# An adaptive-layernorm transformer block on eight cores: part of the first loads issued from ScalarE's queue instead of SyncE's

## The chip, the cores and the metric

The kernel runs on 8 cores of one Trainium2 chip. Each core computes one batch element; the cores exchange nothing, but all of them read the same weights. The time is device microseconds of the slowest core; the median of several executions counts.

## The reference, cut to what matters

```python
mod = (silu(c) @ wmod).reshape(8, 6, 1, -1)          # c [8, 512], wmod [512, 6 * 512]
sa, ca, ga, sb, cb, gb = (mod[:, i] for i in range(6))
ga, gb = sign(ga) * max(|ga|, 0.25), sign(gb) * max(|gb|, 0.25)
h = layernorm(x) * (1 + ca) + sa                     # x [8, 512, 512]
x = x + ga * attention(h, Wq, bq, Wk, bk, Wv, bv, Wo, bo)   # 8 heads of 64
h = layernorm(x) * (1 + cb) + sb
x = x + gb * ffn(h)                                  # silu(h Wg) * (h Wu), then Wd; hidden 1408, integer weights less 128, times a scale
return x
```

## The kernel before, in words

Everything is written out by hand: each engine has one instruction list, and semaphores order the engines. Matrix products run on a high part and a low part of each float32 operand, so every weight is split after its load (`W_hi`, `W_lo`) and so is the modulated, transposed input (`hT_hi`, `hT_lo`).

The opening of the kernel is what the change touches. A core's x is 512 rows, four tiles of 128 (`xr`, ST = 4, 256 KB each). The modulation needs the vectors SA (shift) and CA (scale) first; each is a product of silu(c) with 512 columns of `wmod`, whose 512 rows come as four pieces of 128 rows (KT = 4, 256 KB each). Below, SA0 to SA3 and CA0 to CA3 are these pieces, x0 to x3 the tiles of x; each has a semaphore of its own.

- **SyncE** (SP) issues every load, in this order: the small vectors (`small`, L360), x0 to x3 (L362), SA0 to SA3 and CA0 to CA3 (L344, `load_mod_rows`). Then it waits until SA2 has landed, and goes on with the two halves of Wq, those of Wk, the columns of GA, Wv and the rest (L348, L355).
- **VectorE** (DVE) first turns tanh(c/2), which ScalarE makes, into silu(c) (L1019 to L1024), then takes the statistics of x0, x1, x2, x3 in this order (L1060), waiting for each tile, aggregates them and forms the reciprocal standard deviation with one power on GpSimd (L1379) and a Newton step. After that come the eight weighted row sums: SA0 (L1050), SA1 to SA3 (L1054), CA0 (L1050), CA1 to CA3 (L1054), each waiting for its piece.
- **ScalarE** (ACT) loads its function table, makes `c_th` (L792) and a scaled bias (L793), and normalises the four tiles into `xn` (L896) once the statistics are done.
- **TensorE** (PE) runs 84 transposes of the identity that nobody reads (`keep_warm`, L575), transposes `xn` (L580), sums the SA rows over the partitions (L466), runs 8 more idle transposes, sums the CA rows (L466), and runs 16 more. The modulated `h` is then made by ACT and DVE from PSUM, and the projections of Q and K begin (L450).
- **GpSimd** (POOL) makes `Wq_hi` from the two halves of Wq (L1529).

After the opening come V, eight units of attention (two heads of one half of the rows each), the output projection, and the feed-forward part; the last part is almost all TensorE.

Of the kernel before, what the change touches and what calls it, by code (L numbers as in the profile page):

```python
# [18 lines left out]
P = 128  # L19
CORES = 8  # L20
B, S, F = 8, 512, 512
H, D = 8, 64
HID = 1408
KT = F // P
ST = S // P
# [8 lines left out]
SA, CA, GA, SB, CB, GB = range(6)  # L34
# [30 lines left out]
def adaln_block(nc, x, cols, b_v, b_o, wmod, w_q, w_k, w_v, w_o, w_ffn, out):  # L65
    with ExitStack() as ctx:
# [11 lines left out]
        def sb(name, shape, dt=F32):  # L78
            t = nc.alloc_sbuf_tensor_at(name, shape, dt, offset=at[0])
            place_of[name] = at[0]  # L80
            at[0] += nbytes(shape)
            assert at[0] <= top, (name, at[0], top)
            return t

        def over(name, shape, dt, where):

            place_of[name] = where
            return nc.alloc_sbuf_tensor_at(name, shape, dt, offset=where)

        def sem(name):  # L90
            return ctx.enter_context(nc.semaphore(name))
# [29 lines left out]
        xr = sb("xr", [P, ST, F])  # L121
# [42 lines left out]
        wmod_st = {n: over(f"wmod_stage{n}", [P, KT, F], F32, where) for n, where in mod_places.items()}  # L164
# [40 lines left out]
        x_loaded = [sem(f"x{t}_loaded") for t in range(ST)]  # L205
        mod_row_loaded = {n: [sem(f"mod{n}_rows{k}_loaded") for k in range(KT)] for n in (SA, CA)}
# [123 lines left out]
        def wait_lo_used(engine, use):  # L330

            what, i, m = use
            if what == "up":
                engine.wait_ge(unit_ready, hidden_no(i, m) + 1)
            elif m == MT - 1:
                engine.wait_ge(y_ready, i + 1)
            else:
                engine.wait_ge(lo_used, (MT - 1) * i + m + 1)

        @block.sync  # L340
        def _(sp):
            def load_mod_rows(n):
                for k in range(KT):
                    sp.dma_start(wmod_st[n][:, k, :], wmod[k * P:(k + 1) * P, n * F:(n + 1) * F])\  # L344
                        .then_inc(mod_row_loaded[n][k], 16)

            def load_wmod(n):
                sp.dma_start(wmod_st[n][:, :, :], wmod[:, n * F:(n + 1) * F].rearrange("(k p) n -> p k n", p=P))\  # L348
                    .then_inc(wmod_loaded[n], 16)

            def load_w(n):
                view = (w_q, w_k, w_v, w_o)[n].rearrange("(k p) n -> p k n", p=P)
                for i in range(2):
                    ks = slice(i * KT // 2, (i + 1) * KT // 2)
                    sp.dma_start(w_st[n][:, ks, :], view[:, ks, :]).then_inc(w_loaded[n][i], 16)  # L355

            def load_ffn(m):
                sp.dma_start(w_raw[m][:, :, :], w_ffn[m, :, :, :]).then_inc(ffn_loaded[m], 16)

            sp.dma_start(small[:, :], cols).then_inc(small_loaded, 16)  # L360
            for t in range(ST):
                sp.dma_start(xr[:, t, :], x[t * P:(t + 1) * P, :]).then_inc(x_loaded[t], 16)  # L362
            load_mod_rows(SA)
            load_mod_rows(CA)

            sp.wait_ge(mod_row_loaded[SA][2], 16)
            load_w(0)
            load_w(1)
            load_wmod(GA)
            load_w(2)  # L370
            sp.dma_start(bv_h[:, :], b_v).then_inc(bv_loaded, 16)
            load_w(3)
            load_wmod(GB)
            sp.dma_start(bo_bc[:, :], b_o.partition_broadcast(P)).then_inc(bo_loaded, 16)
            load_ffn(0)
            load_wmod(SB)
            load_wmod(CB)

            sp.wait_ge(v_ready, ST)
            load_ffn(1)  # L380
            load_ffn(2)

            sp.wait_ge(pj_ready, 2 * PAIRS)
            sp.wait_ge(looked, 2)
            load_ffn(3)
            load_ffn(4)
            sp.wait_ge(mod_prod[SB], 1)
            load_ffn(5)
            sp.wait_ge(mod_prod[CB], 1)
            load_ffn(6)  # L390


            for p in range(PAIRS):
                sp.wait_ge(s_ready, 2 * (PAIRS + p) + 2)
                load_ffn(OVER_PAIRS + p)

            def reload(which, before):

                last = before
                for what, i, m in which:  # L400
                    if last is not None:
                        wait_lo_used(sp, last)
                    last = (what, i, m)
                    if what == "up":
                        sp.dma_start(raw_again[:, 0:2, :], w_ffn[m, :, 0:2, :]).then_inc(raw_loaded, 16)
                    else:
                        sp.dma_start(raw_again[:, 2, :], w_ffn[m, :, 2, :]).then_inc(raw_loaded, 16)

            def store_all():

                for s in range(ST):
                    if s < ST - 1:
                        sp.wait_ge(y_added, s + 1)
                    else:
                        sp.wait_ge(y_last, 1)
                    sp.dma_start(out[s * P:(s + 1) * P, :], xr[:, s, :]).then_inc(stored, 16)
                sp.wait_ge(stored, 16 * ST)

            sp.wait_ge(flag_known, 1)
            with sp.If(sp.value_load(big_flag[0:1, 0:1]) == 0):  # L420
                sp.wait_ge(flag_known, 2)
                with sp.If(sp.value_load(big_flag[0:1, 1:2]) == 0):
                    store_all()
                with sp.Else():
                    reload(LATE_LO, None)
                    store_all()
                sp.end_ifs()
            with sp.Else():
                reload(EARLY_LO, None)
                reload(LATE_LO, EARLY_LO[-1])  # L430
                store_all()
            sp.end_ifs()
# [355 lines left out]
        @block.scalar  # L788
        def _(act):

            act.wait_ge(small_loaded, 16)
            act.activation(c_th[:, :], small[:, C0:C0 + KT], ACT.Tanh, scale=0.5).then_inc(silu_step, 1)  # L792
            act.mul(bq_scaled[:, :], small[:, BQ0:BQ0 + PAIRS], QSCALE).then_inc(bq_ready, 1)  # L793
# [845 lines left out]
```

## Time and profile before

| | |
|---|---|
| time, median of 3 | 201.59 us (201.56 to 204.62) |
| profiled execution | 201.95 us, span 200.2 us on its slowest core (core 5) |
| spans of the eight cores | 198.7 to 200.2 us |
| PE, PEld busy (core 5) | 183.7 us (92%), 158.1 us (79%) |
| DVE, ACT, POOL busy (core 5) | 122.6 us (61%), 111.9 us (56%), 109.8 us (55%) |
| x tiles, time from issue to landing | median 5.3 us |
| modulation pieces, time from issue to landing | median 7.7 us |

The span runs from the first to the last instruction of a core; the execution's own time is 1.75 us longer. Busy shares are averages over the whole span and say little about the opening, in which TensorE runs transposes only to be running. Times in the rows below count from the start of the span of the core named.

### The profile page before, as it was taken

The numbers are of one execution on the slowest core, as the hardware profiler recorded it, in microseconds if no ns is written. First come the engines' busy times: TensorE is split into PE (matmuls) and PEld (weight loads), VectorE is DVE, ScalarE is ACT, GpSimd is POOL, SyncE is SP. The second block draws the span as 40 slices with busy tenths as digits, with TensorE's granted clock in tenths as the row PEclk, the third lists the DMA queues.
The fourth block names the chain that finished last, engine by engine and source line by source line (L and its number), as shares of the span: only waits on it lengthen the run. The fifth ranks groups of instructions, "written<-read, shape, count | busy, mean of one in ns | idle before, by whom it ended". The sixth has DMA issues, their size and how long they took to land.

```text
span 200.2 us, 3200 instructions; the slowest of 8 cores (198.7 to 200.2 us)
## 1 busy us (share of the span) xinstructions
PE 183.7 (92%) x1184; PEld 158.1 (79%) x1184; DVE 122.6 (61%) x221; ACT 111.9 (56%) x230; POOL 109.8 (55%) x155
## 2 busy tenths in 40 slices
PE   6998899899999979979799589999999999999991
PEld 6988677567887858856578389997999889999880
DVE  0566996935589987884788847625576214444212
ACT  3051769446698598886978857596246202544200
POOL 1021200199756879988676858677795624434220
PEclk9999999999999999999999958999999999999999
DMA  3999999993380008994150500000000011000011
GB/s 65 273 323 243 333 317 329 188 311 147 88 226 3 0 2 210 271 296 108 61 153 7 151 6 5 2 0 0 3 0 0 3 52 52 0 3 0 0 56 59
DMA packets 8562, 21.76 MB, mean 109 GB/s; under 512 B 864, under 2 KB 864, under 8 KB 8544
## 3 DMA queue, kind: packets, MB, share of 16 engines
q1 hardware_dynamic: 8544, 21.52, 37.1%
q8 instruction: 11, 0.18, 0.4%
q14 instruction: 7, 0.06, 0.1%
HBM read 20.47 MB, written 1.05 MB: 107 GB/s over the span
## 4 chain that ended last, share of the span: by engine, by line
PE 56%; DVE 16%; ACT 14%; POOL 6%; DMA 3%; issue 3%; SPq 1%; DVEq 0%; ACTq 0%
PE banks L619 18%; PE banks L450 6%; PE banks L639 5%; PE banks L638 5%; PE banks L533 5%; PE banks L503 4%; ACT square_out L850 4%; ACT pr L817 3%; DMA xr<-x 3%; PE banks L489 3%; PE banks L551 3%; ACT pt_hi L823 2%; DVE wmod_stage L1054 2%; DVE negmax L1094 2%; PE banks L515 2%
## 5 line engine op out<-in xcount | busy, mean ns | idle before, releaser
L1386 POOL TENSOR_SCALAR pr<-pr,rinv 128x512 f32<-128x512 f32 x32 | 24.0, 761 | 12.3 <-DVE rinv L1099 12.3
L619 PE MATMUL banks<-h_lo,w_ff 128*128 128x256 f32 x176 | 28.5, 283 | 0.0
L619 PE MATMUL banks<-h_hi,w_ff 128*128 128x256 f32 x176 | 28.3, 283 | 0.0
L1516 POOL TENSOR_TENSOR g_lo<-g,g_hi 128x256 fp32r<-128x256 f32 x22 | 16.3, 746 | 18.5 <-ACT g_hi L892 18.3
L1107 DVE TENSOR_TENSOR pt_lo<-banks,pt_hi 128x512 fp32r<-128x512 f32 x32 | 21.7, 685 | 7.4 <-ACT pt_hi L823 7.1
L817 ACT ACTIVATE pr<-banks,negmax 128x512 f32<-128x512 f32 x32 | 22.0, 689 | 6.1 <-DVE negmax L1094 6.0
L619 PEld LDWEIGHTS banks<-h_hi,w_ff 128*128 128x128 f32 x176 | 24.4, 192 | 0.2
L619 PEld LDWEIGHTS banks<-h_lo,w_ff 128*128 128x128 f32 x176 | 24.3, 192 | 0.2 <-POOL h_lo L1510 0.2
L1203 DVE SCALAR_TENSOR_TENSOR a_sb<-tanh_sb,banks 128x256 f32<-128x256 f32 x22 | 9.2, 419 | 21.0 <-ACT tanh_sb L886 21.0
L823 ACT ACTIVATE pt_hi<-banks 128x512 fp32r<-128x512 f32 x32 | 19.0, 597 | 4.0 <-PE banks L503 3.7
L503 PE MATMUL banks<-ident,pr 128*128 128x128 f32 x128 | 18.0, 285 | 2.8 <-POOL pr L1386 2.4
L892 ACT ACTIVATE g_hi<-g 128x256 fp32r<-128x256 f32 x22 | 9.1, 416 | 19.7 <-DVE g L1206 19.7
L503 PEld LDWEIGHTS banks<-ident,pr 128*128 128x128 f32 x128 | 14.9, 146 | 6.4 <-issue 5.2
L1094 DVE TENSOR_REDUCE negmax<-banks 128x2 f32<-128x1024 f32 x16 | 19.2, 1213 | 0.8 <-PE banks L489 0.8
L515 PE MATMUL banks<-pt_hi,v_sb 128*128 128x256 f32 x64 | 18.4, 317 | 1.3 <-DVE a L1118 1.2
L886 ACT ACTIVATE tanh_sb<-banks,sg_half 128x256 f32<-128x256 f32 x22 | 10.4, 472 | 13.7 <-PE banks L619 13.4
L639 PE MATMUL banks<-w_ff,g_lo 128*128 128x512 f32 x44 | 17.1, 390 | 0.0
L638 PE MATMUL banks<-w_ff,g_hi 128*128 128x512 f32 x44 | 17.1, 390 | 0.0
L575 PE MATMUL banks<-ident 128*128 128x128 f32 x114 | 15.4, 297 | 1.7 <-POOL ident L1374 1.7
L516 PE MATMUL banks<-pt_lo,v_sb 128*128 128x256 f32 x64 | 16.7, 292 | 0.0
L1500 POOL TENSOR_SCALAR w_ff<-w_raw 128x1536 fp32r<-128x1536 int32 x11 | 16.2, 1481 | 0.0
L850 ACT ACTIVATE square_out<-w_raw 128x1536 bf16<-128x1536 int32 x11 | 16.2, 1472 | 0.0
(139 smaller groups left out, 380.2 us busy)
## 6 DMA issues: line engine op xcount, KB each, us to landing
w_raw<-w_ffn SPq DMA_DIRECT2D x11, 768.0 KB, 8.2
wmod_stage<-wmod SPq DMA_DIRECT2D x4, 1024.0 KB, 17.7
wmod_stage<-wmod SPq DMA_DIRECT2D x8, 256.0 KB, 7.7
xr<-x SPq DMA_DIRECT2D x4, 256.0 KB, 5.3
w_stage<-w_q SPq DMA_DIRECT2D x2, 512.0 KB, 8.1
w_stage<-w_k SPq DMA_DIRECT2D x2, 512.0 KB, 10.9
w_stage<-w_v SPq DMA_DIRECT2D x2, 512.0 KB, 14.5
w_stage<-w_o SPq DMA_DIRECT2D x2, 512.0 KB, 12.7
```

The costliest lines, as they stand in the source:

```text
L503: mm = pe.transpose(TB[n % 2][:, j * HALF + st * P:j * HALF + (st + 1) * P], pr[:, u % 2, 2 * st + w, js], ident[:, :])
L515: pe.matmul(PVB[:, 0:HALF], lhs, pt_hi[:, w, j, :], start=(j == 0), stop=False)
L516: mm = pe.matmul(PVB[:, 0:HALF], lhs, pt_lo[:, w, j, :], start=False, stop=(j == KT - 1))
L619: mm = pe.matmul(bank[:, j * HALF:(j + 1) * HALF], lhs, rhs, start=(n == 0), stop=(n == KT * parts - 1))
L638: pe.matmul(Y[s], g_hi[:, m, cs], w_ff[m][:, 2, :], start=(m == 0), stop=False)
L639: mm = pe.matmul(Y[s], g_lo[:, m, cs], w_ff[m][:, 2, :], start=False, stop=last and not general)
L817: act.activation(pr[:, u % 2, n, :], SC[n], ACT.Exp, bias=negmax[:, u % 2, n:n + 1], scale=1.0, accum_out=ssum[:, u % 2, n:n + 1]).then_in ...
L823: act.activation(pt_hi[:, w, 2 * jj:2 * jj + 2, :], TB[n % 2].rearrange("p (j s) -> p j s", s=HALF), ACT.Copy).then_inc(pt_hi_done, 1)
L850: act.activation(square_out[m >= 2][:, :, :], w_raw[m][:, :, :], ACT.Square, accum_out=squares[:, m:m + 1]).then_inc(looked, 1)
L1094: dve.tensor_reduce(negmax[:, u % 2, 2 * st:2 * st + 2], psum[:, 2 * st:2 * st + 2, :], AXX, ALU.max, negate=True).then_inc(max_done, 1)
L1107: dve.tensor_tensor(pt_lo[:, w, js, :].rearrange(flat), TB[n % 2], pt_hi[:, w, js, :].bitcast(F32).rearrange(flat), ALU.subtract)\
L1386: pool.tensor_scalar(row_, row_, rinv[:, u % 2, n:n + 1], 1.0, ALU.mult, ALU.mult)\
```

## The change

Two of the four tiles of x (x1 and x3) and the four pieces of CA are issued by ScalarE, as the first six instructions of its list; SyncE keeps the small vectors, x0, x2 and the pieces of SA. Nothing else moves: the waits, the order of the arithmetic and SyncE's wait for SA2 are as they were.

```diff
         @block.sync
-            def load_mod_rows(n):
-                for k in range(KT):
-                    sp.dma_start(wmod_st[n][:, k, :], wmod[k * P:(k + 1) * P, n * F:(n + 1) * F])\
-                        .then_inc(mod_row_loaded[n][k], 16)
...
             sp.dma_start(small[:, :], cols).then_inc(small_loaded, 16)
-            for t in range(ST):
+            for t in (0, 2):
                 sp.dma_start(xr[:, t, :], x[t * P:(t + 1) * P, :]).then_inc(x_loaded[t], 16)
-            load_mod_rows(SA)
-            load_mod_rows(CA)
+            for k in range(KT):
+                sp.dma_start(wmod_st[SA][:, k, :], wmod[k * P:(k + 1) * P, SA * F:(SA + 1) * F])\
+                    .then_inc(mod_row_loaded[SA][k], 16)
 
             sp.wait_ge(mod_row_loaded[SA][2], 16)
             load_w(0)
...
         @block.scalar
+            for t in (1, 3):
+                act.dma_start(xr[:, t, :], x[t * P:(t + 1) * P, :]).then_inc(x_loaded[t], 16)
+            for k in range(KT):
+                act.dma_start(wmod_st[CA][:, k, :], wmod[k * P:(k + 1) * P, CA * F:(CA + 1) * F])\
+                    .then_inc(mod_row_loaded[CA][k], 16)
             act.wait_ge(small_loaded, 16)
             act.activation(c_th[:, :], small[:, C0:C0 + KT], ACT.Tanh, scale=0.5).then_inc(silu_step, 1)
```

SyncE's list before, from its start (`wmod_stage0` is SA, `wmod_stage1` is CA; the line numbers are those of the kernel before):

```order
L360 DMA small_52<-cols 128x38
L362 DMA xr_76<-x 128x512 x4
L344 DMA wmod_stage0_105<-wmod 128x512 x4
L344 DMA wmod_stage1_106<-wmod 128x512 x4
L355 DMA w_stage0_99<-w_q 128x2x512 x2
L355 DMA w_stage1_100<-w_k 128x2x512 x2
```

SyncE's list now, from its start (line numbers of the changed kernel):

```order
L355 DMA small_52<-cols 128x38
L357 DMA xr_76<-x 128x512 x2
L359 DMA wmod_stage0_105<-wmod 128x512 x4
L350 DMA w_stage0_99<-w_q 128x2x512 x2
L350 DMA w_stage1_100<-w_k 128x2x512 x2
```

Two x tiles and the four CA pieces are gone, so that Wq now stands directly behind the SA pieces (and behind the wait for the third of them).

ScalarE's list before, from its start:

```order
L792 ACT_TABLE_LOAD
L792 ACTIVATE c_th_54<-small_52 128x4
L793 ACTIVATE bq_scaled_56<-small_52 128x4
L896 ACTIVATE xn_104<-xr_76,shift_68,rstd_66 128x512 x4
L900 ACTIVATE modc_59<-banks,ones_50 128x4
```

ScalarE's list now, from its start:

```order
L788 DMA xr_76<-x 128x512 x2
L790 DMA wmod_stage1_106<-wmod 128x512 x4
L793 ACT_TABLE_LOAD
L793 ACTIVATE c_th_54<-small_52 128x4
L794 ACTIVATE bq_scaled_56<-small_52 128x4
L897 ACTIVATE xn_104<-xr_76,shift_68,rstd_66 128x512 x4
```

The six DMA issues stand ahead of the table load and of `c_th`, on which VectorE's first instructions wait.

## Rows read from the trace of the kernel before

**Rows 1.** The page, chain that ended last: its share of the span by engine.
```profile
PE 56%; DVE 16%; ACT 14%; POOL 6%; DMA 3%; issue 3%; SPq 1%; DVEq 0%; ACTq 0%
```

**Rows 2.** The chain of waits, core 5: start us, us, what.
```profile
2.57 6.53 DMA xr<-x
...
14.59 0.75 DVE wmod_stage L1054
```

**Rows 3.** Timeline of DVE, core 5: start, us, operation, idle before and releaser.
```profile
3.27 0.16 DVE L1024 SCALAR_TENSOR_TENSOR sgu_half<-small 128x11 f32<-128x11 f32 x1
5.56 0.69 DVE L1060 BATCH_NORM_STATS2 stats<-xr 128x6 f32<-128x512 f32 x1 [2.12 <-DMA xr<-x]
6.90 1.29 DVE L1060 BATCH_NORM_STATS2 stats<-xr 128x6 f32<-128x512 f32 x2 [0.65 <-DMA xr<-x]
9.13 0.69 DVE L1060 BATCH_NORM_STATS2 stats<-xr 128x6 f32<-128x512 f32 x1 [0.94 <-DMA xr<-x]
...
12.27 0.49 DVE L1050 TENSOR_SCALAR wmod_stage<-wmod_stage,c_silu 128x512 f32<-128x512 f32 x1
```

**Rows 4.** Timeline of PE, core 5.
```profile
1.70 11.34 PE L575 MATMUL banks<-ident 128*128 128x128 f32 x84 [1.70 <-POOL ident L1374]
13.24 0.66 PE L580 MATMUL banks<-ident,xn 128*128 128x128 f32 x4 [0.21 <-ACT xn L896]
...
18.36 1.10 PE L466 MATMUL banks<-ones,wmod_stage 128*128 128x64 f32 x8 [0.62 <-DVE wmod_stage L1054]
```

**Rows 5.** Timeline of SyncE's issues: x, SA3, CA1, CA3, Wq on core 5.
```profile
1.18 1.82 SPq L362 DMA_DIRECT2D xr<-x  x4
...
4.73 0.58 SPq L344 DMA_DIRECT2D wmod_stage<-wmod  x1
...
5.88 0.43 SPq L344 DMA_DIRECT2D wmod_stage<-wmod  x1
...
6.87 0.76 SPq L344 DMA_DIRECT2D wmod_stage<-wmod  x1
...
11.66 0.90 SPq L355 DMA_DIRECT2D w_stage<-w_q  x2
```

**Rows 6.** DMA issues of SA3, CA1, CA3 (core 5): KB, us to landing.
```profile
wmod_stage<-wmod SPq DMA_DIRECT2D x1, 256.0 KB, 7.5
...
wmod_stage<-wmod SPq DMA_DIRECT2D x1, 256.0 KB, 7.9
...
wmod_stage<-wmod SPq DMA_DIRECT2D x1, 256.0 KB, 9.0
```

**Rows 7.** Windows, core 5: PE, PEld, DVE, ACT, POOL busy; PEclk, DMA share, GB/s.
```profile
3.00:4.00 1.00, 1.00 (x7) 1.00 (x6) 0.40 (x4) 0.00 (x0) 0.00 (x0) 1.00 0.49 27
```

**Rows 8.** Timeline of SyncE, core 2: the issue of CA3.
```profile
7.03 0.65 SPq L344 DMA_DIRECT2D wmod_stage<-wmod  x1
```

**Rows 9.** DMA issue of CA3 on core 2: KB, us to landing.
```profile
wmod_stage<-wmod SPq DMA_DIRECT2D x1, 256.0 KB, 8.8
```

**Rows 10.** The chain of waits, core 2: the product with SA3.
```profile
14.13 0.75 DVE wmod_stage L1054
```

**Rows 11.** The cores: span and mean granted TensorE clock.
```profile
core 0: 198.7 us, clock 1.000
...
core 2: 199.9 us, clock 0.983
```

**Rows 12.** Timeline of ACT, core 5.
```profile
0.72 1.28 ACT L792 ACT_TABLE_LOAD   x1 [0.72 <-PEq L1631]
2.69 0.20 ACT L792 ACTIVATE c_th<-small 128x4 f32<-128x4 f32 x1 [0.68 <-DMA small<-cols]
```

**Rows 13.** Timeline of POOL, core 5: the second half of Wq.
```profile
21.02 1.04 POOL L1529 TENSOR_SCALAR Wq_hi<-w_stage 128x1024 fp32r<-128x1024 f32 x1 [0.90 <-DMA w_stage<-w_q]
```

**Rows 14.** Timeline of PE, later: core 5, then core 0.
```profile
116.02 1.94 PE L569 MATMUL banks<-ident,xn 128*128 128x128 f32 x8 [2.68 <-DVE xn L1168]
...
115.89 1.06 PE L569 MATMUL banks<-ident,xn 128*128 128x128 f32 x8 [2.68 <-DVE xn L1168]
```

## The prediction, made before the changed kernel had run

> **What bounds the kernel now.** I read the chain that ended last, first. DMA has 3% of it [rows 1], and that is one piece, the wait for the last tile of x: 6.53 us up to 9.1 [rows 2], 3.3% of the span. No other transfer ends a wait on the chain, so whatever the change does it does in the first 19 us, and a shift there is carried to the end by engines that wait for one another.
>
> The timeline of VectorE comes next. It takes the statistics of each tile as it lands: x0 at 5.56 us, x1 and x2 from 6.90, x3 at 9.13 [rows 3]. The last of them ends at 9.82, and 2.45 us later, at 12.27, the eight row products begin, SA0 first [rows 3]. They run without a gap: SA3 starts at 14.59 [rows 2], and right behind the last CA product, at 18.36, TensorE sums the CA rows after waiting 0.62 us for it [rows 4]. From SA3's start to that sum it is 3.77 us of arithmetic and handover. So VectorE is the bound from 9.1 to 18.4, fed by x at its start; the pieces of SA and CA land ahead of their use. How far ahead is in the issues: SA3 is issued at 4.73 and lands 7.5 us later, at 12.23; CA1 at 5.88 + 7.9 = 13.78; CA3 at 6.87 + 9.0 = 15.87 [rows 5, 6]. SA3 has 2.4 us to spare.
>
> **The change, part by part.** *Issue.* SyncE needs 1.82 us to issue four tiles [rows 5], 0.46 us each. Now x1 can go out at 0.72, when ScalarE is ready [rows 12], instead of x0 at 1.18: the stream may start up to 0.46 us sooner. It may also start no sooner: between 3 and 4 us only 27 GB/s moved [rows 7], although all of x had been issued by 3.0, so the issue isn't what the first bytes wait for. Bounds 0 and 0.46; I take 0.2, nearer to the row with the stall.
>
> *Order of arrival, the main term.* Before, the twelve transfers of 256 KB stood in one queue and landed in the order of their use: x, SA, CA. Now two queues of six are open together, and no row shows two queues at once. Three orders are possible: the two alternate, or one of them is served ahead of the other. No row prefers one, so I take alternation: x0 with x1, x2 with x3, SA0 with CA0, and so on, each pair complete when the second of two transfers landed before.
> - x2 and x3 then land together at about 9.13, and two statistics remain instead of one: 1.29 us [rows 3] instead of 0.69, so the chain is 0.6 us later at SA0 and would reach SA3 at 14.59 + 0.6 = 15.2.
> - SA1 comes with CA1 in the place of the eighth transfer (12.23), before it is wanted; SA2 with CA2 in the tenth (13.78), at about its time; SA3 with CA3 in the last, 15.87. SA3's product waits until then: 15.87 - 14.59 = **+1.28 us** on core 5. The 0.6 us lies inside that wait and costs nothing; if SA3 came sooner, it would be what is left.
> - On core 2 CA3 is issued at 7.03 and lands 8.8 us later [rows 8, 9], at 15.83, and SA3's product started at 14.13 [rows 10]: **+1.70 us**. Its span is 199.9 [rows 11], so it becomes the slowest core: 199.9 + 1.70 - 0.2 = 201.4, against 201.3 for core 5.
>
> Bounds of this term: nothing can put SA3 later than last of twelve at the same rate, so 1.70 is the upper end unless the bytes come slower; the lower end is 0.6 - 0.46, if SA3 is in time.
>
> The Trainium skill (DMA: Bandwidth & Descriptors, section "Queues, rings and completion order") says that each DMA engine goes round the queues that have work for it, packet by packet. That is the alternation taken above. The same page (section "Issuing engines are not separate DMA queues") says that issuing from several engines saves only the sequencer's issue time, as the transfers share the same engines; by it alone the change could gain at most the 0.46 us of issue and would lose the rest to the order.
>
> *ScalarE's list.* Six issues now stand ahead of the table load: 6 x 0.46 to 6 x 0.76 (the extremes of [rows 5]) = 2.8 to 4.6 us, then the load's 1.28 us [rows 12]: `c_th` starts at 4.8 to 6.6 instead of 2.69. VectorE's small operations end 0.74 us after that start (3.43 against 2.69, [rows 3, 12]), so its first statistics can start at 5.5 to 7.3. The cover is the first pair of tiles (6.9) and the gap to the second (two statistics, 1.29 us, fit before 9.13 from any start up to 7.8). Nothing, then; past 7.8 it would cost one for one, up to the 0.67 us that SA3's wait still covers.
>
> *Wq.* SyncE issues it when SA2 has landed: 11.66 before [rows 5], about 13.78 now. Its second half was taken up by GpSimd at 21.02 after a wait of 0.90 [rows 13]; VectorE's chain moves by more than a microsecond, which leaves that slack, provided Wq lands when it did. It stands in a full stream and not behind its own latency, so I cost this at nothing; the price if not is a rival.
>
> *Sum.* Slowest span 201.4 against 200.2, +1.2 us. The profiled execution took 201.95, 1.75 above its span, so it would be 203.15; the median of the runs is 0.36 below the profiled one: **202.8 us**. With the bounds of the issue term and of the two cores the forecast itself reaches from 202.0 to 203.6.
>
> **The rivals.** *A: two queues feed the DMA engines better, no loss or a small gain.* Decided by whether SA3 has landed when VectorE wants it. For it: the stall at 27 GB/s and the dips of one queue might be filled by a second. For SA3 to be in time at 14.59 all 3.1 MB must be through 1.28 of the 11.9 us between 4.0 and 15.87 sooner, a rate 12% higher, and x then also comes sooner, which pays for its second statistic. Against it: nothing in the rows shows spare rate. What it could bring is capped by TensorE: its 84 transposes end at 13.04, 0.2 us before it turns to `xn`, and the later wait is 0.62 [rows 4], so at most 0.83 us can be gained however early x comes. Span 199.4 to 200.7, time 200.8 to 202.1; I would say 201.4.
>
> *B: Wq comes late.* If Wq's landing follows its issue, 2.1 us later, its second half is at GpSimd at 23.1 and ready at 24.2, while TensorE, 1.2 us later than before, wants it by about 23.5: 0.7 us more, and VectorE's and ScalarE's splits behind it a little: +2.1 in all, 203.7. For it: GpSimd already waits for Wq, 0.90 [rows 13]. Against: the stream before it is never empty.
>
> *C: one queue is served ahead.* If ScalarE's came first, x2 would be eighth of twelve and land at 12.23 instead of 9.13: +3.1 and the second statistic inside it, 204.9; the other way round x3 is late by as much. Nothing speaks for either.
>
> *D: the clock.* Waiting 2.68 us before line 569, TensorE then took 1.94 us for eight transposes on core 5 and 1.06 on core 0 after the same wait [rows 14], where core 0's granted clock stayed at 1.000 [rows 11]; from there core 5 needed 84.2 us to its end and core 0 82.8. If the opening's wait, 0.62 us now and about 1.3 in my forecast, let the clock fall, up to 1.4 us come on top: 204.2. The opening's wait is half of that one.
>
> **How the numbers follow.** Forecast 0.50, A 0.28, B 0.12, C 0.05, D 0.05. About 2%, 4 us, is what a measurement of this kernel can tell from no change; only C, or B and D together, come near +4, and A is capped at -0.8: slower 0.04, faster 0.01, same 0.95. The range takes in the forecast, nearly all of A, B and D: 200.8 to 204.4; outside it are C and the edge of A, with what else may go wrong not over 0.2.
>
> **What would show it.** The statistics in two pairs, the second pair starting near 9 us; a wait for `wmod` ahead of the fourth product of SA, ending between 15.4 and 16.3; CA's four products without waits behind it; the sum over the CA rows starting at 19.3 to 19.8; `c_th` between 4.8 and 6.6 with no wait of the statistics for it; Wq's first issue near 13.8 and GpSimd's second copy still near 21; a granted clock of 1.0 up to 30 us. I am wrong if no wait for SA pieces shows, if the statistics start after 7.8, or if TensorE's first projections wait for Wq.

## The result, and the profile after

The changed kernel took 203.51 us in the median of 14 runs, beside 201.96 us for 14 runs of the kernel before; the ratio is **1.0073, with a 95% interval of 1.0053 to 1.0093**. Executions in which one die (four of the cores) ran over 1% longer at a lower granted clock, or that took over 1.5% more than the fastest of their kernel, are left out of every ratio here, and three of the profiles below are of such executions: the second of the changed kernel, that of Wq issued early and that of CA behind x2. The forecast of 202.8 us on 201.59 was a ratio of 1.006. So a small loss was forecast, and one of nearly that size came. Whether it came by the way that the prediction told is another question, and the answer is: only in part.

| | before | after |
|---|---|---|
| profiled execution, us | 201.95 | 202.31 |
| its slowest core, span in us | 200.2 (core 5) | 200.5 (cores 0 and 4) |
| mean span of its 8 cores, us | 199.39 | 200.09 |
| last statistic of x ends, mean of 8 cores, us | 9.36 | 9.87 |
| sum of the CA rows starts, mean of 8 cores, us | 17.92 | 18.60 |
| the same, earliest and latest core, us | 17.59, 18.37 | 18.12, 19.14 |

The profiled execution of the changed kernel is the fastest of its 14 runs, so its slowest core shows less than the median lost. Its mean over the cores is the better measure: +0.70 us, and the sum of the CA rows is 0.68 us later. In the mean of the cores, the loss in this execution was made in the first 19 us, and carried.

The chain that ended last by engine answers to [rows 1]; it is core 0's now:

```profile
PE 54%; DVE 17%; ACT 14%; POOL 6%; DMA 4%; issue 3%; SPq 0%; DVEq 0%; ACTq 0%
```

DMA has 4% of it instead of 3%, and still as one piece. The chain of waits of core 0 (start us, us, what) answers to [rows 2]:

```profile
1.64 7.23 DMA xr<-x
8.89 1.30 DVE stats L1061 x2
```

Behind the last tile there are two statistics now, 1.30 us. Core 5 has them too, in the timeline of all engines that answers to [rows 3 to 5, 12, 13] (start, us, engine, operation, idle before and releaser; its line numbers have shifted by a few):

```profile
0.72 0.89 ACTq L788 DMA_DIRECT2D xr<-x  x2
1.64 2.65 ACTq L790 DMA_DIRECT2D wmod_stage<-wmod  x4
2.10 2.67 SPq L359 DMA_DIRECT2D wmod_stage<-wmod  x4
...
5.61 0.20 ACT L793 ACTIVATE c_th<-small 128x4 f32<-128x4 f32 x1
...
6.35 1.28 DVE L1061 BATCH_NORM_STATS2 stats<-xr 128x6 f32<-128x512 f32 x2
...
8.55 1.29 DVE L1061 BATCH_NORM_STATS2 stats<-xr 128x6 f32<-128x512 f32 x2 [0.92 <-DMA xr<-x]
...
12.29 0.49 DVE L1051 TENSOR_SCALAR wmod_stage<-wmod_stage,c_silu 128x512 f32<-128x512 f32 x1
13.87 2.13 SPq L350 DMA_DIRECT2D w_stage<-w_q  x2
13.88 1.61 DVE L1055 SCALAR_TENSOR_TENSOR wmod_stage<-wmod_stage,c_silu 128x512 f32<-128x512 f32 x2 [0.23 <-DMA wmod_stage<-wmod]
...
18.50 1.10 PE L462 MATMUL banks<-ones,wmod_stage 128*128 128x64 f32 x8 [0.74 <-DVE wmod_stage L1055]
...
21.99 1.04 POOL L1530 TENSOR_SCALAR Wq_hi<-w_stage 128x1024 fp32r<-128x1024 f32 x1 [2.64 <-DMA w_stage<-w_q]
...
23.18 1.18 PE L446 MATMUL banks<-hT_hi,Wq_hi 128*128 128x512 f32 x4 [0.42 <-POOL Wq_hi L1530]
```

On this core x is complete sooner (8.55 us instead of 9.13) and the extra statistic uses that up: the row products begin at 12.29, before at 12.27. SA2 is waited for 0.23 us. SA3 is not waited for at all: it is the second of the two products that start at 13.88. Then, 23.18 us into the span, TensorE waits 0.42 us in its first projection, because GpSimd waited 2.64 us for the second half of Wq. Before, that wait was 0.90 [rows 13], and on this core TensorE waited for no weight.

Core 0, now the slowest with core 4, got its x late. Its timeline of VectorE:

```profile
7.44 1.29 DVE L1061 BATCH_NORM_STATS2 stats<-xr 128x6 f32<-128x512 f32 x2 [1.41 <-DMA xr<-x]
8.89 1.29 DVE L1061 BATCH_NORM_STATS2 stats<-xr 128x6 f32<-128x512 f32 x2 [0.16 <-DMA xr<-x]
...
12.63 0.49 DVE L1051 TENSOR_SCALAR wmod_stage<-wmod_stage,c_silu 128x512 f32<-128x512 f32 x1
13.23 2.47 DVE L1055 SCALAR_TENSOR_TENSOR wmod_stage<-wmod_stage,c_silu 128x512 f32<-128x512 f32 x3
```

No piece of SA is waited for here. On core 1 two are, SA1 and SA2, and its sum of the CA rows is the latest of all, 19.14 (its span is 199.8 all the same, as its granted clock stayed at 1.000 to the end):

```profile
13.23 0.75 DVE L1055 SCALAR_TENSOR_TENSOR wmod_stage<-wmod_stage,c_silu 128x512 f32<-128x512 f32 x1 [0.56 <-DMA wmod_stage<-wmod]
14.51 1.61 DVE L1055 SCALAR_TENSOR_TENSOR wmod_stage<-wmod_stage,c_silu 128x512 f32<-128x512 f32 x2 [0.53 <-DMA wmod_stage<-wmod]
```

Of the eight cores, three wait for SA1 or SA2 (0.23 to 1.09 us in sum), none for SA3. The landings on core 5 say why. Two issues, x1 at 0.72 and SA3 at 3.84 (KB, us from issue to landing), answer to [rows 6]:

```profile
xr<-x ACTq DMA_DIRECT2D x1, 256.0 KB, 2.7
...
wmod_stage<-wmod SPq DMA_DIRECT2D x1, 256.0 KB, 10.7
```

x1, issued by ScalarE while SyncE issues `cols`, lands alone at 3.42. ScalarE's queue is from then on one transfer ahead, and the landings come as x1; x0 and x3; x2 and CA0; SA0 and CA1; SA1 and CA2; SA2 and CA3; SA3. SA3 is the last of twelve, as forecast, but at 14.54 instead of 15.87. The windows of core 5 (busy shares of PE, PEld, DVE, ACT and POOL, granted clock, DMA share, GB/s) show what stood behind it, after and then before:

```profile
3.00:4.00 1.00, 1.00 (x7) 1.00 (x6) 0.00 (x0) 0.00 (x0) 0.00 (x0) 1.00 0.71 188
...
13.00:14.00 1.00, 0.77 (x8) 0.67 (x7) 0.77 (x2) 1.00 (x3) 0.00 (x0) 1.00 0.44 162
14.00:15.00 1.00, 1.00 (x11) 0.93 (x10) 0.90 (x2) 1.00 (x2) 0.00 (x0) 1.00 0.12 23
```

```profile
13.00:14.00 1.00, 0.79 (x8) 0.69 (x7) 0.89 (x2) 1.00 (x3) 0.00 (x0) 1.00 1.02 307
14.00:15.00 1.00, 1.00 (x11) 0.93 (x10) 0.90 (x2) 1.00 (x2) 0.00 (x0) 1.00 0.82 217
```

Before, Wq had been issued at 11.66 [rows 5], and the stream went on at 217 to 307 GB/s. Now Wq is issued when SA2 has landed, at 13.87, when the twelve are nearly through, and the DMA engines run all but empty for more than a microsecond (23 GB/s).

### The profile page after: what moved, and what is told of

Same layout as the page of the kernel before. It is cut to its first block, busy times and chain, and to the rows that moved or that the text cites. A ratio compares the mean times of both kernels' runs of the same rounds, so it can differ in the third digit from the quotient of the medians.

```text
span 200.5 us, 3200 instructions; the slowest of 8 cores (199.2 to 200.5 us)
## 1 busy us (share of the span) xinstructions
PE 183.2 (91%) x1184; PEld 157.3 (78%) x1184; DVE 122.5 (61%) x221; ACT 111.7 (56%) x230; POOL 110.3 (55%) x155
## 4 chain that ended last, share of the span: by engine, by line
PE 54%; DVE 17%; ACT 14%; POOL 6%; DMA 4%; issue 3%; SPq 0%; DVEq 0%; ACTq 0%
PE banks L615 18%; PE banks L446 6%; PE banks L635 5%; PE banks L634 5%; PE banks L529 5%; ACT square_out L851 4%; DMA xr<-x 4%; ACT pr L818 3%; PE banks L499 3%; PE banks L485 3%; PE banks L547 3%; ACT pt_hi L824 2%; DVE wmod_stage L1055 2%; DVE negmax L1095 2%; POOL pr L1387 2%
## 5 line engine op out<-in xcount | busy, mean ns | idle before, releaser
L893 ACT ACTIVATE g_hi<-g 128x256 fp32r<-128x256 f32 x22 | 9.2, 416 | 19.7 <-DVE g L1207 19.7
L499 PE MATMUL banks<-ident,pr 128*128 128x128 f32 x128 | 17.2, 276 | 2.8 <-POOL pr L1387 2.4
L511 PE MATMUL banks<-pt_hi,v_sb 128*128 128x256 f32 x64 | 17.9, 311 | 1.5 <-DVE a L1119 1.3
L499 PEld LDWEIGHTS banks<-ident,pr 128*128 128x128 f32 x128 | 14.2, 141 | 6.4 <-issue 5.2
L887 ACT ACTIVATE tanh_sb<-banks,sg_half 128x256 f32<-128x256 f32 x22 | 10.4, 471 | 14.4 <-PE banks L615 14.1
L571 PE MATMUL banks<-ident 128*128 128x128 f32 x114 | 15.9, 303 | 1.7 <-POOL ident L1375 1.7
L635 PE MATMUL banks<-w_ff,g_lo 128*128 128x512 f32 x44 | 17.1, 390 | 0.0
L634 PE MATMUL banks<-w_ff,g_hi 128*128 128x512 f32 x44 | 17.1, 390 | 0.0
L571 PEld LDWEIGHTS banks<-ident 128*128 128x128 f32 x114 | 15.0, 160 | 1.7 <-POOL ident L1375 1.7
```

Of the source, the lines that this page charges most:

```text
L499: mm = pe.transpose(TB[n % 2][:, j * HALF + st * P:j * HALF + (st + 1) * P], pr[:, u % 2, 2 * st + w, js], ident[:, :])
L511: pe.matmul(PVB[:, 0:HALF], lhs, pt_hi[:, w, j, :], start=(j == 0), stop=False)
L571: pe.transpose(PVB[:, 0:P], ident[:, :], ident[:, :])
L634: pe.matmul(Y[s], g_hi[:, m, cs], w_ff[m][:, 2, :], start=(m == 0), stop=False)
L635: mm = pe.matmul(Y[s], g_lo[:, m, cs], w_ff[m][:, 2, :], start=False, stop=last and not general)
```

## The experiments

Four causes stood for trial. **Order:** x comes in pairs, and two statistics are left behind the last. **R:** SA stands a place behind CA on the queues, so VectorE waits for SA's pieces. **B**, the rival of that name: Wq is issued late and lands late. **G**, which the traces after suggested: GpSimd's copy of Wq meets VectorE's products and slows them. All edits below are against the changed kernel, and each ratio is against the kernel before, run on the same chip. The expectations call Order theory S and B theory L; their theory W is R and B together; e1 to e12 are the kernels, in brackets below. Kernels e9 to e12 ran on another chip than e1 to e8, so where one of each group is compared by its times in us, the chip differs too; each such time is read from one profile.

**The changed kernel again (e5).** No edit.

> The changed kernel unedited, for a second profile and more executions: 1.005 to 1.009 of the kernel before. Theory S (pairs of x, statistics) puts the start of the sum over the CA rows 0.5 us later than before on every core. Theory R (the pieces of SA arrive behind their use) shows waits for wmod on several cores. Theory G (new, from the trace of e1 and e3: GpSimd's copy of Wq, which now finds Wq landed while VectorE still forms the CA products, and VectorE's product that starts beside such a copy takes 1.3 to 1.6 us instead of 0.75) shows at least one core on which a CA product takes more than 1.2 us, and that core is late by 0.6 us or more.

1.0084 (1.0056 to 1.0113); statistics end at 9.76 in the mean, the sum of the CA rows starts at 18.55. Both agree with the first profile. TensorE's first projections waited for Wq on three cores, 0.45, 0.45 and 1.89 us; on the last (core 6), the second half was issued at 14.18 and landed at 22.28. What that core lost is more than its wait: from 24 to 30 us its granted clock was 0.50, the lower of its two levels (1.2 GHz), and it went from the sum of the CA rows to the next such sum, that of GA, in 21.21 us, where four others took 17.05 to 17.12. Its span, 204.3, is the longest; the next is 201.1. No product of VectorE was slowed on any of the 16 cores of the two profiles, which speaks against G in this kernel.

**x alone on two queues (e1).** CA's four loads go back to SyncE, behind SA's.

```diff
@@ sync
             for k in range(KT):
                 sp.dma_start(wmod_st[SA][:, k, :], ...
+            for k in range(KT):
+                sp.dma_start(wmod_st[CA][:, k, :], ...
@@ scalar
-            for k in range(KT):
-                act.dma_start(wmod_st[CA][:, k, :], ...
```

> One part of the change alone: x1 and x3 from ScalarE's queue, SA and CA both from SyncE's. Theory S: x1 and x0, x3 as in the changed kernel, but x2 has no CA piece beside it and lands near 8.0; the last statistic ends near 9.5, 0.2 us later than on a middling core before: 1.001 of the kernel before. Theory W: SA lands in order and in time and Wq is issued at about 11.5 as before, so the loss is gone: 1.000. If 1.007 stays, ScalarE's queue by itself or something behind the opening is what costs.

1.0036 (1.0000 to 1.0071); statistics end at 9.78, the sum starts at 18.74. No piece of SA or CA was waited for on any core and TensorE waited for no `Wq_hi`, so R and B are gone with the edit; the statistics are as late as in the changed kernel, so Order is not. On core 5 all four run in one piece, since VectorE takes them in the order x0, x1, x2, x3 and x0 is the second to land:

```profile
7.07 2.47 DVE L1061 BATCH_NORM_STATS2 stats<-xr 128x6 f32<-128x512 f32 x4 [3.04 <-DMA xr<-x]
```

Here G did show, on four cores: Wq, issued earlier again, meets the CA products (more of that under the last heading).

**The statistics in the order of arrival (e10)**, the kernel of the last trial with one more edit:

```diff
-            for t in range(ST):
+            for t in (1, 0, 3, 2):
                 dve.wait_ge(x_loaded[t], 16)
```

> e7 without holding GpSimd: it tells the statistics' order from the hold. Theory S alone: the order was the gain of e7 over e1, and the time stays at 0.999. Theory G: Wq lands from 16 to 18 us, GpSimd's copies meet the CA products again, single products take 1.3 to 1.6 us on three or more cores, and the time is 1.001 to 1.003.

0.9996 (0.9978 to 1.0014); statistics end at 8.88 instead of 9.78, the sum starts at 17.87 instead of 18.74. Core 5 again:

```profile
3.87 0.68 DVE L1061 BATCH_NORM_STATS2 stats<-xr 128x6 f32<-128x512 f32 x1
7.12 1.89 DVE L1061 BATCH_NORM_STATS2 stats<-xr 128x6 f32<-128x512 f32 x3 [2.56 <-DMA xr<-x]
```

One statistic is done while the second transfer is still on its way. The same order of statistics in the changed kernel itself, with CA left on ScalarE (e3):

> The changed kernel, with VectorE taking the statistics in the order in which the tiles now land: x1, x0, x3, x2. Theory S (the loss is x0 and x2 in the second place of their pairs: x1 lies landed from 3.4 us while VectorE waits for x0 until 6.3 to 7.4, and two statistics are left after the last tile): only one statistic stays behind x2, so the last one ends near 9.5 instead of 10.2 on core 0, the sum over the CA rows starts 0.6 us sooner on the cores without a wait for the modulation pieces, and the time falls from 1.007 of the kernel before to about 1.004. Theory W (the loss is the pieces of SA landing later and Wq being issued 2 us later, which hold single cores up): the eight products only wait longer, and the time stays at 1.007.

1.0052 (1.0018 to 1.0086): statistics end sooner, 9.56, but the sum starts later, 19.13. Core 5 shows where the gain went:

```profile
12.51 0.75 DVE L1055 SCALAR_TENSOR_TENSOR wmod_stage<-wmod_stage,c_silu 128x512 f32<-128x512 f32 x1 [1.07 <-DMA wmod_stage<-wmod]
13.81 1.62 DVE L1055 SCALAR_TENSOR_TENSOR wmod_stage<-wmod_stage,c_silu 128x512 f32<-128x512 f32 x2 [0.55 <-DMA wmod_stage<-wmod]
```

VectorE now waits for SA2 on all eight cores and for SA1 on six, and on three cores the last CA product is slowed beside GpSimd's copy (G), 0.25 us in the mean of the eight. So Order and R lie one over the other: with x in pairs the products start late enough for SA on most cores, and without that SA's place in the stream is what is late.

**SA ahead of CA: the two exchange queues (e12)**, with the statistics in the order of arrival and GpSimd's copy held until the CA products are done.

```diff
@@ sync
-                sp.dma_start(wmod_st[SA][:, k, :], ...
+                sp.dma_start(wmod_st[CA][:, k, :], ...
@@ scalar
-                act.dma_start(wmod_st[CA][:, k, :], ...
+                act.dma_start(wmod_st[SA][:, k, :], ...
@@ gpsimd
+                pool.wait_ge(mod_prod[CA], 1)
                 pool.wait_ge(w_loaded[0][i], 16)
```

> The changed kernel with the two modulation vectors swapped between the queues (SA from ScalarE's, whose transfers land one place ahead, CA from SyncE's), the statistics in the order x1, x0, x3, x2, GpSimd held. Theory R (in e3 the pieces of SA, late by 0.2 to 1.1 us on all cores, took the place of the saved statistic): SA1 and SA2 land about 0.9 us sooner, the waits for wmod shrink below 0.4 us, and the sum over the CA rows starts near 18.1 on average instead of the 19.1 of e3; 1.002 of the kernel before. If the waits don't shrink, it stays near 1.005.

1.0027 (1.0013 to 1.0042); statistics end at 9.63, the sum starts at 18.23. The longest wait left, on core 4, is for SA3; two other cores have 0.19 and 0.22:

```profile
14.84 0.75 DVE L1055 SCALAR_TENSOR_TENSOR wmod_stage<-wmod_stage,c_silu 128x512 f32<-128x512 f32 x1 [0.32 <-DMA wmod_stage<-wmod]
```

R is shown by the waits: with the same statistics order, SA on the queue that is one transfer ahead leaves these three of the waits of 0.2 to 1.1 us that eight cores had, and the sum is 0.9 us sooner. Of that, 0.25 us can be the held copy's, a second edit in this kernel, as it takes G away too; and Wq goes out 1.5 us sooner in the mean, which the ratio includes.

**Wq issued before SA is through (e4).** In the changed kernel SyncE waits for SA0 instead of SA2.

```diff
-            sp.wait_ge(mod_row_loaded[SA][2], 16)
+            sp.wait_ge(mod_row_loaded[SA][0], 16)
             load_w(0)
```

> The changed kernel, with SyncE waiting for SA0 instead of SA2 before it issues Wq: Wq goes out near 10.7 instead of 13.6 us. Theory W (Wq's late issue leaves the DMA engines without work from 13 to 15 us and Wq late on some cores): the gap of 135 and 20 GB/s closes, Wq's second half lands before 20.5 on all cores, and the time falls to about 1.004. It also tells why SA3 landed at 14.4 and not at 15.9: if that is because nothing else was open behind the twelve transfers, SA3 lands at 15 to 16 again here, VectorE waits for it 0.3 to 1 us, and the time doesn't fall. Theory S: the statistics are untouched, 1.007.

1.0147 (1.0053 to 1.0241; from three runs). Core 0, timeline of VectorE, its last three SA products:

```profile
13.32 0.75 DVE L1055 SCALAR_TENSOR_TENSOR wmod_stage<-wmod_stage,c_silu 128x512 f32<-128x512 f32 x1
15.65 0.75 DVE L1055 SCALAR_TENSOR_TENSOR wmod_stage<-wmod_stage,c_silu 128x512 f32<-128x512 f32 x1 [1.57 <-DMA wmod_stage<-wmod]
16.65 0.75 DVE L1055 SCALAR_TENSOR_TENSOR wmod_stage<-wmod_stage,c_silu 128x512 f32<-128x512 f32 x1 [0.25 <-DMA wmod_stage<-wmod]
```

Here SA is waited for until about as late as the prediction drew it, though most of the wait is for SA2: Wq goes out at 11.69, SA3 lands at 16.64, and its product starts at 16.65 instead of some 14.95 on core 0 of the changed kernel. On this core the last of the twelve lands at 16.24 before the change and at 16.64 here, with Wq in the stream beside it, and at 14.35 in the changed kernel without; in the mean of the cores at 16.0, 15.9 and 14.5. Rushing Wq is no repair: what it gains behind, SA loses ahead. G slowed products on every core here, and on three cores the granted clock fell to 0.50 for a while between 19 and 29 us, so the ratio is not the price of SA's wait alone.

**Wq late, and nothing else.** Two kernels with x alone on two queues, the statistics in the order of arrival and GpSimd's copy held; they differ in one line. The first (e7) leaves SyncE's wait at SA2:

> x1 and x3 from ScalarE's queue, SA and CA from SyncE's (as in e1), with the statistics in the order x1, x0, x3, x2 and GpSimd held as in e6. Theory S with G: x0 still lands at 6.8 to 7.8, but only three statistics stay behind it, so they end near 9.3 as before, no piece of SA is waited for, no product is slowed: 1.000 of the kernel before, against 1.0036 of e1. If either S or G is not a cause, the time stays between 1.002 and 1.004.

0.9986 (0.9972 to 1.0001); statistics end at 8.67, the sum starts at 17.44. The second (e9) waits for CA2, so that Wq is issued with almost nothing left in front of it, as in the changed kernel:

```diff
-            sp.wait_ge(mod_row_loaded[SA][2], 16)
+            sp.wait_ge(mod_row_loaded[CA][2], 16)
             load_w(0)
```

> e7 with one suspected cost put back by itself: SyncE waits for CA2 instead of SA2 before it issues Wq, so that Wq goes out at about 13.5 us as in the changed kernel, and not at 10.8. Theory L (Wq's late issue costs: on single cores GpSimd has the second half of Wq only after 22 us and TensorE waits for it; in the two profiles of the changed kernel 5 of 16 cores waited 0.3 to 1.9 us): some cores wait for GpSimd's copy, and the time goes from 0.9986 of the kernel before to 1.002 to 1.005. If Wq's issue is hidden, as the prediction had it, the time stays at 0.999.

**1.0097 (1.0061 to 1.0132)**, with the opening as it was: statistics end at 8.85, the sum starts at 17.53. Timelines of core 0, Wq at 11.31 first, then at 13.73:

```profile
11.31 0.90 SPq L350 DMA_DIRECT2D w_stage<-w_q  x2
...
19.79 1.04 POOL L1531 TENSOR_SCALAR Wq_hi<-w_stage 128x1024 fp32r<-128x1024 f32 x1 [1.14 <-DMA w_stage<-w_q]
...
22.35 1.43 PE L449 MATMUL banks<-hT_hi,Wq_hi 128*128 128x512 f32 x5 [0.24 <-DVE hT_hi L1228]
```

```profile
13.73 1.26 SPq L350 DMA_DIRECT2D w_stage<-w_q  x2
...
21.19 1.95 POOL L1531 TENSOR_SCALAR Wq_hi<-w_stage 128x1024 fp32r<-128x1024 f32 x1 [2.95 <-DMA w_stage<-w_q]
...
23.29 2.90 PE L449 MATMUL banks<-hT_hi,Wq_hi 128*128 128x512 f32 x6 [1.88 <-POOL Wq_hi L1531]
```

GpSimd gets the second half 1.4 us later and takes 1.95 us over it, and TensorE waits 1.88 us. Six of eight cores wait so, 1.06 us in the mean of all eight, against 0.08 in the first kernel; the mean span over the runs of the ratio grew from 199.18 to 200.08, or by 0.84 when each is set beside the kernel before on its own chip (199.22 and 199.28). That is the price of a late Wq, but on the cores that set the time the wait is only half of it. Four cores wait 1.88 or 1.89 us. On three of them (0, 2 and 4) the granted clock falls to 0.50 for 3.4 us, in the wait or behind it, and on the fourth (6) it stays at 1.00. The same six matmuls on core 6, then core 0 and core 6 in the same two microseconds (busy us, number of instructions, then granted clock, DMA share, GB/s):

```profile
23.30 1.62 PE L449 MATMUL banks<-hT_hi,Wq_hi 128*128 128x512 f32 x6 [1.89 <-POOL Wq_hi L1531]
...
24.00:26.00 2.00, 2.00 (x7) 1.54 (x6) 2.00 (x4) 1.06 (x1) 0.00 (x0) 0.50 0.99 279
...
24.00:26.00 2.00, 2.00 (x10) 1.61 (x10) 2.00 (x4) 1.92 (x2) 0.00 (x0) 1.00 1.03 304
```

Core 0 takes 2.90 us over them, core 6 1.62. From the sum of the CA rows to that of GA, cores 0, 2 and 4 take 19.7 to 19.9 us, core 6 takes 18.4, and the two cores without a wait 17.0 and 17.1. The spans of the three are 200.7 to 201.1, the longest of the profile; core 6 has 199.3, and the other four 198.4 to 199.3. So this is B and, on some cores, the prediction's rival D (the clock) brought on by it.

**GpSimd's copy held (e6)**, in the changed kernel, by the one line under gpsimd in the diff of the exchange above.

> The changed kernel, with GpSimd made to wait for the last CA product before it copies Wq, so that no copy can run beside VectorE's products. Theory G: all CA products take 0.75 us, no core is late for that reason, and the time falls by 0.2 to 0.5%, from 1.007 to 1.003 to 1.005 of the kernel before. Theory S or R alone: the products were the same length before, and the time stays at 1.007; the copies themselves (2.1 us from 18.7) end before TensorE wants them at 22.2.

1.0059 (1.0037 to 1.0081), which overlaps the changed kernel's own 1.0084 (1.0056 to 1.0113) on the same chip; the sum of the CA rows is no sooner, 18.77. G is not what the change lost. In the kernel with x alone on two queues, where G does occur, the sum is at 17.87 without the hold and at 17.44 with it, and the ratio 0.9996 and 0.9986, within both intervals; the two ran on different chips.

**Attempts at a faster kernel.** All x on SyncE, and ScalarE loads CA only when x2 has landed (e2):

```diff
@@ sync
-            for t in (0, 2):
+            for t in range(ST):
@@ scalar
-            for t in (1, 3):
-                act.dma_start(xr[:, t, :], ...
-            for k in range(KT):
-                act.dma_start(wmod_st[CA][:, k, :], ...
...
             act.mul(bq_scaled[:, :], ...
+            act.wait_ge(x_loaded[2], 16)
+            for k in range(KT):
+                act.dma_start(wmod_st[CA][:, k, :], ...
```

> The other part alone: all of x from SyncE's queue; ScalarE makes its tanh and the bias first, waits for x2 and then issues the four pieces of CA. Theory S: x lands one by one as before, one statistic is left after x3, no loss: 1.000. Theory W: SA2 and SA3 come in pairs with CA pieces at about 13.8 and 14.4 where VectorE wants them at 13.2 and 14.1 on a middling core, and Wq is issued about 2 us later than before: 0.3 to 0.7 us lost on some cores, 1.003.

0.9982 (0.9948 to 1.0016): statistics end at 9.02, the sum starts at 17.72, but two cores wait for Wq, 2.27 and 0.78 us; on the first the granted clock is 0.50 from 24 to 30 us, and its span, 204.0, is the longest by 3 us. Going further, SA is held back too until x1 has landed, and CA until x3, with the copy held (e8):

```diff
@@ sync
-            for t in (0, 2):
+            for t in range(ST):
...
+            sp.wait_ge(x_loaded[1], 16)
@@ scalar
+            act.wait_ge(x_loaded[3], 16)
             for k in range(KT):
                 act.dma_start(wmod_st[CA][:, k, :], ...
```

> A version meant to beat both: all of x from SyncE's queue in order, SA issued only when x1 has landed, CA from ScalarE's queue only when x3 has landed, GpSimd held as in e6. If what lies open behind x slows the last tile (a DMA engine that runs ahead takes from one that is behind, as Wq did with SA3 in e4), x3 lands near 8.0 instead of 8.6, and the sum over the CA rows starts near 17.6, where TensorE's own work ends: 0.997 of the kernel before. If it doesn't, x3 stays at 8.6, the pieces of SA come 1 us later than before, and the time is 1.000 to 1.004.

1.0085 (1.0051 to 1.0119), slower: the statistics are the earliest of all, 8.41, but SA's and CA's pieces are then waited for, up to 2.25 us on core 7, and the sum starts at 19.01. Last (e11), the first kernel of the pair above with 72 instead of 84 transposes ahead of `xn`, in case TensorE was what kept its opening from paying:

```diff
-WARM_START, WARM_ROWS, WARM_SCALE, WARM_NORM = 84, 2, 8, 16
+WARM_START, WARM_ROWS, WARM_SCALE, WARM_NORM = 72, 2, 8, 16
```

> A version meant to beat both: e7 with 72 instead of 84 idle transposes of TensorE at the start. In e7 the CA sum of three cores starts as soon as TensorE is through with its own earlier work (SA sum at 15.6 to 16.1, CA sum 1.72 later), so the transposes are the bound there. If so, those cores start 0.5 us or more sooner, and the time is 0.996 to 0.998 of the kernel before. If the granted clock falls in the opening or x is the bound on the slowest cores anyway, 0.999 or more.

0.9989 (0.9977 to 1.0001), the sum at 17.25, where 0.996 to 0.998 had been hoped for. Neither this kernel nor the first of the attempts can be told from the kernel before.

## Why the prediction was right in size, and where its steps failed

**Right: the place, in the first profile.** Only the opening changed there: the sum of the CA rows moved by 0.68 us and the mean span of the same profile by 0.70 (in the second profile, as much again was lost between 19 and 36 us; see Wq below). The two queues did alternate, x came in pairs but for x1, and two statistics stood behind the last. `c_th` ran at 5.28 (core 0) and 5.61 (core 5), forecast 4.8 to 6.6, and it cost nothing: on core 5 VectorE's small operations end as x0 lands, and the second pair lands only after the first two statistics are done. Wq's first issue was at 13.60 and 13.87, forecast 13.8. That the DMA engines go round the queues with work, as the Trainium skill has it (DMA: Bandwidth & Descriptors, section "Queues, rings and completion order"), agrees with the pairs of landings, 0.2 to 0.4 us apart on core 5.

**Failed: the main term.** SA3 last of twelve at 15.87 and a wait of 1.28 to 1.70 us for it. It was last, but landed at 14.54 on core 5, and no core waited for it; the sum of the CA rows, forecast at 19.3 to 19.8, started at 18.12 to 19.14. The 15.87 was read from one queue's stream with Wq behind it. The change moves Wq too, so SA3 landed with almost nothing of Wq beside it, and the stream itself ran ahead (rival A, below). The trial with Wq early, which differs in one line, put the landing back to 15.9 in the mean of the cores; in the pair of kernels with Wq at 11.0 and at 13.7 (in the mean) the same step is smaller, 14.9 and 14.4. What was waited for, on three cores of either profile, was SA1 or SA2, as ScalarE's queue got one transfer ahead through its first issue at 0.72.

**Mis-sized: the pair of statistics.** Costed at 0.6 us and then hidden in SA3's wait. With that wait gone it is what shows: the last statistic ends 0.51 us later in the mean, though on core 5 not at all, while the last tile of x lands at 8.6 in the mean of the cores in both kernels. On core 0, x0 landed at about 7.4, so that even the first two statistics ran late. Turning the order of statistics, with CA on SyncE, gave 0.90 us back. The 0.51 is rough: four profiles of kernels whose first 10 us are the same (this one, its second, the held copy and Wq early) end the statistics at 9.87, 9.76, 9.84 and 10.38. The 0.90 is firmer, as all four profiles with x alone on two queues and the order of arrival end them at 8.67 to 8.88.

**Failed: Wq at nothing.** The reason given was that it "stands in a full stream and not behind its own latency". The stream ran all but empty, at 23 GB/s, just where Wq was issued. GpSimd's second copy was to stay near 21; it came at up to 22.37. TensorE waited for Wq on five of the 16 cores of two profiles, 0.29 to 1.89 us, which is one of the things named as proof of an error. This is rival B, which had 0.12; its price of 0.7 us lies inside what was measured, and the pair of kernels that differ only in this cost 0.8 to 0.9 us in the mean span. Since the time is that of the slowest core, and the two profiles show different cores struck, B can cost the time more than its mean.

**Rival D, the clock,** had 0.05, and it came by another wait than the one named. In both profiles of the changed kernel the granted clock stayed at 1.00 up to 30 us on every core but one; that one is core 6 of the second profile, behind its 1.89 us for Wq, and it lost some 4 us, about what the prediction gave for B and D together. After the opening the clock took the same from both kernels: in the profiles before and after, from the sum of the CA rows to the end, cores with a mean granted clock of 1.000 needed 180.7 to 181.1 us and cores with 0.983 needed 181.8 to 182.0, so the shift of the mean isn't the clock's. **Rival C** did not come: neither queue was served ahead of the other but for x1.

**Rival A** had its condition met and not its gain. SA3 landed at 14.54 on core 5, before the 14.59 by which A wanted it, and the stream did run ahead. The first 11 us of core 5, in which Wq moves in neither kernel, after and then before (busy us, granted clock, DMA share, GB/s):

```profile
0.00:11.00 11.00, 9.30 (x67) 9.30 (x68) 3.59 (x13) 1.58 (x3) 1.32 (x9) 1.00 0.75 220
...
0.00:11.00 11.00, 9.30 (x67) 9.30 (x68) 3.70 (x13) 1.58 (x3) 1.34 (x9) 1.00 0.72 186
```

It is 196 to 226 GB/s on the eight cores now and was 171 to 186. The lead went into CA, which now comes beside x and SA: CA0 landed at 8.7 on core 5, where it had landed at 13.1, long before it is wanted. With x alone on two queues and its statistics in the order of arrival the lead does show: the statistics end 0.5 to 0.7 us sooner than in the kernel before, though the time cannot be told from it. The Trainium skill (DMA: Bandwidth & Descriptors, section "Issuing engines are not separate DMA queues") says that another issuing engine saves issue time alone. Here the 0.46 us saved at the first issue would be 0.1 MB at 220 GB/s, an estimate, and core 5 moved 0.37 MB more by 11 us, so the measurement goes further than that sentence; what brought the rest stays open.

So the size was right by luck, because terms exchanged places: 1.28 for SA3 didn't come, and about 0.5 for the statistics, 0.2 for SA1 and SA2, and TensorE's wait for Wq (0.09 us in the mean of the first profile's cores, 0.35 of the second's, where core 6's clock adds to it) did. What the runs without a profile lost beyond that is only partly known: the mean span over the ten runs of the ratio is 200.48, 0.39 more than in the profiled one, which was the fastest. Losses like core 6's can be a part: two of these ten runs have a core with a mean granted clock of 0.974 or 0.975, below any in the two profiles but core 6's 0.967, and it is the slowest of its run (202.3 and 203.4). No trace shows the rest.

## What to carry to other kernels

Loads put on a second queue change the order of arrival, and here that order took back what a stream some 0.3 MB ahead could have given; so write down the new order of landings and set each beside its use, in the order in which the user takes them. Don't read the price of a late landing from a stream in which something else followed, and ask of each transfer that is issued upon a landing what is still in flight when it goes out: if nothing is, it is late even when it is not slow. On eight cores whose slowest sets the time, a wait that strikes a few of them at a time can still set it, and where TensorE is the one that waits, look at the granted clock behind the wait before pricing it.

## What the runs showed of the hardware beyond that

The stall between 3 and 4 us, 27 GB/s on core 5 [rows 7], was not a fixed cost of the start: with x1 out at 0.72 on the second queue, 188 GB/s moved in it. Yet x0, now issued by SyncE beside it, landed at about 6.3 instead of 5.5.

TensorE's granted clock fell to 0.50 (1.2 GHz) in the opening on 13 cores of the 14 profiles, for 3.4 or 6.8 us each, in or behind a wait of TensorE of 1.6 to 2.3 us, for VectorE's products or for Wq. Nine other cores waited as long and did not fall to it. The same wait of 1.9 us cost some 1.3 us up to the sum of the GA rows where the clock stayed, 2.7 us with a fall of 3.4 us, and 4.1 us with one of 6.8.

GpSimd and VectorE can stop one another. With x alone on two queues, core 7 shows a copy of Wq and a CA product starting together:

```profile
16.38 1.05 POOL L1530 TENSOR_SCALAR Wq_hi<-w_stage 128x1024 fp32r<-128x1024 f32 x1 [5.15 <-DMA w_stage<-w_q]
16.38 1.58 DVE L1055 SCALAR_TENSOR_TENSOR wmod_stage<-wmod_stage,c_silu 128x512 f32<-128x512 f32 x1
```

The product took 1.58 us instead of 0.75, and the next, beside the second copy, 1.52. In other places the copy lost: 1.44 us instead of 1.04 on core 5 of the changed kernel. The Trainium skill (SBUF — State Buffer, section "SBUF: two separate sides") says that a VectorE operation with two inputs in SBUF and a GpSimd operation that reads SBUF take their shared ports as an exclusive lock. The durations agree: one runs at its own time and the other is longer by most of it.
